# Sums by node in a two-layer graph network: f32 messages and marks in place of three bf16 parts

### What is the reference?

```python
def _L0_gnn_ref(x, edge_attr, ...):
    x_t = _mlp2(x, W1n, b1n, W2n, b2n)
    e_t = _mlp2(edge_attr, W1e, b1e, W2e, b2e)
    msgs = x_t[src] * e_t * dp_scale
    aggregated = jax.ops.segment_sum(msgs, dst, num_segments=num_nodes)
    out = x + aggregated * res_w
    ...                       # layer norm of out
def _L1_gnn_ref(x, edge_index, W, b):
    ...
    for _ in range(K):        # K = 2
        msgs = edge_weight[:, None] * h[col]
        h = jax.ops.segment_sum(msgs, row, num_segments=n)
    return h @ W.T + b
x = _layernorm(x + _L0_gnn_ref(...)); x = _layernorm(x + _L1_gnn_ref(x, ...))
```

### What does the change do?

Marks and messages stay f32. One matmul of 65 columns sums a tile and half of the marks, where there were three of 65, 64 and 64 columns in bf16. The five kinds of operations that made the parts, their semaphores and their waits go: seven copies of the high part a group, two subtractions, and the middle and low parts. A column of ones sits beside the messages, which are 65 wide now. The f32 marks lie where the parts were; VectorE waits for the sums of the group before the last, and TensorE for the messages themselves.

```diff
-        OH = sb("OH", [P, K, 2 * P], bf16)
+        OH = H_all[:, :, :].rearrange("p b f -> p (b f)").rearrange("p (k e) -> p k e", k=K)
...
-        iota_2 = sb("iota_2", [P, 2 * P], bf16)
+        iota_2 = sb("iota_2", [P, 2 * P])
...
                     for k in range(Q * s, Q * s + W_OF[s]):
                         for half in range(2):
-                            for t in range(3):
-                                w = width if t == 0 else D
-                                mm = nc.tensor.matmul(sums[:, q, half * width:half * width + w],
-                                                      OH[:, k, half * P:(half + 1) * P],
-                                                      parts[:, k, t, 0:w], start=False, stop=False)
+                            mm = nc.tensor.matmul(sums[:, q, half * width:(half + 1) * width],
+                                                  OH[:, k, half * P:(half + 1) * P],
+                                                  data[:, k, :], start=False, stop=False)
...
                 for s in range(S):
                     if (t := ahead(g, q, s + 2)) is not None:
                         add_bias(t[0], t[2])
-                    if s == 1:
-                        e.wait_ge(v2.done, g + 1)
-                    if s > 0:
-                        high_of_step(g, q, s - 1)
-                    if s == 3 and (t := group_before(i, g, q)) is not None:
-                        make_low(e, v2, t[0], msg[:, t[1], :, 0:D], parts_2[:, t[1]])
                     mark_same(g, q, s)
-                high_of_step(g, q, S - 1)
-                make_mid(e, v2, g, msg[:, q, :, 0:D], parts_2[:, q])
...
                 if (t := group_before(i, g, q)) is not None:
-                    e.wait_ge(v2.low, t[0] + 3)
-                    sum_by_node(e, v2, regs, *t, 0, parts_2[:, t[1]], D + 1)
+                    e.wait_ge(s_msg, through(step(t[0], S - 1)))
+                    sum_by_node(e, v2, regs, *t, 0, msg[:, t[1]], D + 1)
...
-                e.wait_ge(v2.low, g + 1)
+                e.wait_ge(v2.done, g + 1)
...
                 message(S - 1)
-                make_rest1(e, v2, g, msg[:, q, :, 0:D], parts_2[:, q])
                 if (t := group_before(i, g, q)) is not None:
                     mark_and_add(e, regs, *t, 0, dst_flat, tab, D + 1)
-                make_rest2(e, v2, g, msg[:, q, :, 0:D], parts_2[:, q])
```

More of the change, by code:

```diff
@@ L44, in gnn_two_layers @@
     R = IDS + 2
-    PW = D + 2
+    PW = D + 1
     Q = 4
@@ L91, in gnn_two_layers @@
         X = sb("X", [P, BP, D])
-        PARTS_W = 2 * K * 3 * PW // 2
         TAB_W = (B + 1) * (D + 1)
-        WORK_W = 2 * K * D + 2 * S * P
+        WORK_W = 2 * K * PW + 2 * S * P
         ROWS_W = 2 * K * D
@@ L109, in gnn_two_layers @@
         U = sb("U", [P, BP, D])
-        H_all = sb("H", [P, B + 1, D])
+        H_all = sb("H", [P, B + 2, D])
         H = H_all[:, 0:B, :]
         cell = sb("cell", [P, T], i32)
-        msg = work[:, 0:2 * K * D].rearrange("p (q k f) -> p q k f", q=2, k=K)
-        ea = work[:, 2 * K * D:WORK_W].rearrange("p (q s e) -> p q s e", q=2, s=S)
+        msg = work[:, 0:2 * K * PW].rearrange("p (q k f) -> p q k f", q=2, k=K)
+        ea = work[:, 2 * K * PW:WORK_W].rearrange("p (q s e) -> p q s e", q=2, s=S)
         eaT = sb("eaT", [P, 4, P])
@@ L183, in gnn_two_layers @@
         added = sb("added", [P, 2, 2, D])
-        dst_g = OH[:, :, :].rearrange("p k e -> p (k e)").bitcast(i32)
-        parts_2 = H_all[:, :, :].rearrange("p b f -> p (b f)")[:, 0:PARTS_W].bitcast(bf16)\
-            .rearrange("p (q k t f) -> p q k t f", q=2, k=K, t=3)
+        dst_g = sb("dst_g", [P, GE], i32)
         src_g = tab[:, GE:2 * GE].bitcast(i32)
@@ L286, in __init__ @@
             def __init__(self, tag):
[L287 to L291, removed]
                 self.done = sem(f"{tag}_group_summed")
@@ L373, in a_block @@
                                       "the ranges hold block numbers of the nodes of edges")
[L377 to L396, removed]
         def mark_and_add(e, regs, g, q, which, ids, table, width):
@@ L431, in add_last, with sum_by_node @@
                 .then_inc(s_added, 1)
-        def sum_by_node(e, v, regs, g, q, which, parts, width):
+        def sum_by_node(e, v, regs, g, q, which, data, width):
             seen, free = regs
@@ L747, in _ @@
             add_bias(0, 1)
[L748 to L754, removed]
             def edge_copies(i, g, q):
@@ L758, in edge_copies @@
                         add_bias(t[0], t[2])
-                    if s == 1:
-                        e.wait_ge(v2.done, g + 1)
-                    if s > 0:
-                        high_of_step(g, q, s - 1)
-                    if s == 3 and (t := group_before(i, g, q)) is not None:
-                        make_low(e, v2, t[0], msg[:, t[1], :, 0:D], parts_2[:, t[1]])
                     mark_same(g, q, s)
-                high_of_step(g, q, S - 1)
-                make_mid(e, v2, g, msg[:, q, :, 0:D], parts_2[:, q])
             over_groups(e, edge_copies, apart=1)
-            make_low(e, v2, G - 1, msg[:, 0, :, 0:D], parts_2[:, 0])
             def deviation(n):
@@ L909, in edge_network @@
                 if (t := group_before(i, g, q)) is not None:
-                    e.wait_ge(v2.low, t[0] + 3)
-                    sum_by_node(e, v2, regs, *t, 0, parts_2[:, t[1]], D + 1)
+                    e.wait_ge(s_msg, through(step(t[0], S - 1)))
+                    sum_by_node(e, v2, regs, *t, 0, msg[:, t[1]], D + 1)
             over_groups(e, edge_network, apart=1)
-            e.wait_ge(v2.low, G - 1 + 3)
-            sum_by_node(e, v2, regs, G - 1, 0, 0, parts_2[:, 0], D + 1)
+            e.wait_ge(s_msg, through(step(G - 1, S - 1)))
+            sum_by_node(e, v2, regs, G - 1, 0, 0, msg[:, 0], D + 1)
             def hop(h, seg, ig):
@@ L1085, in _ @@
                 e.wait_ge(s_digst[a], 16 * stores_to(a, N_DIGITS))
-            nc.vector.memset(parts_2[:, :, :, 0, D:PW], 1.0)
+            nc.vector.memset(msg[:, :, :, D:PW], 1.0)
             nc.vector.memset(left, 1.0).then_inc(s_lr, 1)
```

### What did one profiled run look like?

How to read it: one execution, slowest core, us unless ns; L and a number is a source line. 1 busy time by engine, 2 the same in 40 slices (tenths; PEclk the granted TensorE clock), 3 DMA queues, 4 the chain that set the end, 5 groups by cost and what they waited for, 6 DMA issues and landing times. The chain is left out here.

```text
span 15271.8 us, 163408 instructions
## 1 busy us (share of the span) xinstructions
PE 7058.3 (46%) x57426; PEld 5463.4 (36%) x57427; DVE 3849.7 (25%) x7667; ACT 3107.8 (20%) x3921; POOL 6742.6 (44%) x6540
## 2 busy tenths in 40 slices
PE   5455555555555555455455110000111159975996
PEld 3344333333333333333333010000000048855995
DVE  1432322222222222232223040000000024452443
ACT  1122111111111111111111000000000036533662
POOL 0544444444444444444444727777777730003000
PEclk9655555555555555555555555555555579877996
DMA  7332200000000000000000010000000035434651
GB/s 243 129 112 99 99 22 20 20 20 22 20 20 20 22 21 20 20 21 20 20 21 20 2 30 7 0 0 7 6 6 6 6 88 164 149 110 118 188 184 52
DMA packets 638397, 823.10 MB, mean 54 GB/s; under 512 B 275756, under 2 KB 501320, under 8 KB 637776
## 3 DMA queue, kind: packets, MB, share of 16 engines
q1 hardware_dynamic: 402720, 696.54, 14.3%
q0 software_dynamic: 208736, 115.45, 4.3%
q10 hardware_dynamic: 26826, 9.90, 0.3%
HBM read 596.07 MB, written 225.22 MB: 54 GB/s over the span
## 5 line engine op out<-in xcount | busy, mean ns | idle before, releaser
L651 POOL DMA_INDIRECT arena<-node_rows,idx x3125 | 3162.2, 1012 | 4432.4 <-DVE arena L1117 3197.4
L665 POOL DMA_INDIRECT counts<-weight,cell x3125 | 3310.1, 1059 | 964.6 <-issue 964.6
L448 PE MATMUL sums<-H,OH 128*128 128x64 bf16 (+1 forms) x20550 | 1719.3, 234 | 3802.9 <-issue 3349.2
L930 PE MATMUL bank<-arena 128*128 x20832 | 2214.5, 254 | 2723.7 <-DVE arena L1194 1392.1
L930 PEld LDWEIGHTS bank<-arena 128*128 128x128 bf16 x20832 | 1829.1, 101 | 2864.7 <-issue 2855.0
L448 PEld LDWEIGHTS sums<-H,OH 128*128 128x128 bf16 x20550 | 1225.6, 122 | 4296.9 <-issue 3818.3
L786 ACT ACTIVATE arena<-arena 128x1792 bf16<-128x1792 uint8 x868 | 1472.8, 1697 | 4483.0 <-remote 3298.0
L1194 DVE CAST arena<-arena 128x1792 bf16<-128x1792 uint8 x868 | 945.6, 1093 | 4340.5 <-remote 3256.7
L1107 DVE SCALAR_TENSOR_TENSOR hidden_v<-hidden_v 128x256 f32<-128x256 f32 x875 | 351.5, 403 | 4930.7 <-ACT hidden_v L743 4630.5
L743 ACT ACTIVATE hidden_v<-bank,b1e_c 128x256 f32<-128x256 f32 x875 | 400.2, 457 | 5795.1 <-PE bank L873 5401.7
L682 POOL DMA_INDIRECT arena<-hop_parts,node_of_row x248 | 234.7, 946 | 1704.4 <-DMA hop_parts<-arena 1623.4
(11 more groups left out here) (181 smaller groups left out, 4575.2 us busy)
## 6 DMA issues: line engine op xcount, KB each, us to landing
arena<-counts SPq DMA_DIRECT2D x1736, 224.0 KB
counts<-X SPq DMA_DIRECT2D x124, 1568.0 KB
arena<-in_edge_attr SPq DMA_DIRECT2D x125, 448.0 KB, 3.3
arena<-node_rows,idx POOLq DMA_INDIRECT x3125
counts<-weight,cell POOLq DMA_INDIRECT x3125
hop_parts<-arena ACTq DMA_DIRECT2D x2, 4704.0 KB, 19.4
digits<-H SPq DMA_DIRECT2D x12, 781.2 KB
X<-digits SPq DMA_DIRECT2D x250, 37.5 KB
```

What stands on the lines that cost most here:

```text
L448: mm = nc.tensor.matmul(sums[:, q, half * width:half * width + w], OH[:, k, half * P:(half + 1) * P], parts[:, k, t, 0:w], start=False, st ...
L651: e.indirect_dma_start(out=rows[:, q, k, :], out_offset=None, in_=node_rows, in_offset=bass.IndirectOffsetOnAxis(ap=idx[:, q, k:k + 1], ax ...
L665: e.indirect_dma_start(out=put_to, out_offset=bass.IndirectOffsetOnAxis(ap=cell[:, t:t + 1], axis=0), in_=weight[:, t:t + 1], in_offset=No ...
L930: mm = nc.tensor.matmul(o, ring[:, a, b, :], moving, start=False, stop=False)
```

### How fast was the old version?

| | before |
|---|---|
| median of 3 runs | 15268.44 us |
| the profiled execution | 15273.63 us |
| its span in the profile | 15271.8 us |
| TensorE matmul busy | 7058.3 us (46%) |
| VectorE, ScalarE busy | 3849.7 us (25%), 3107.8 us (20%) |
| GpSimd busy | 6742.6 us (44%) |
| mean granted TensorE clock | 0.592 |

### Did it help?

The edit cost 4.5% of the run time.

The changed kernel takes 15942.38 us (median of 8 runs, 15933.02 to 15951.65) against 15264.87 us before (8 runs, 15240.09 to 15283.2). The ratio is 1.0446, 95% interval 1.0434 to 1.0457: 677 us slower, outside the predicted range of 13,500 to 14,650 us.

What follows compares the result with a forecast made beforehand. TensorE, slowly fed during indirect transfers, was taken to bound the kernel to about 8,500 us. Savings of 1,160 and 110 us less 170 were put at 1,100, plus 100 for clock: 14,070 us, range 13,500 to 14,650.

Steps and rivals of the forecast that it cites:

- TensorE sets the pace: Up to about 8,500 us, TensorE bounds the groups: 44.6 us of slowly delivered sums, then a 20.6 us network.
- 200 instructions in place of 300 fit better into the slow delivery: In a visit's sums, 100 f32 records of 0.29 us, 29 us of work, replace 150 bf16 matmuls.
- a group becomes 53 to 55 us: Per group: 29 us sum, 20.6 network, some 3 marks; puts groups save 12 us each (1,160), first 28 some 4 (110).
- The operations that made the three bf16 parts: Work taken from VectorE and ScalarE matters less: only 1.8 us stand before the marks.
- Second visits: 17 visits without transfers to hide in, each about 20 us dearer, half of them perhaps: 170 us given back.
- A higher granted clock: Denser TensorE work might raise the clock above 0.5, saving up to 500 us; chance one in three, half credited: 100.
- The strongest way to the other side: Starved network still waits for the last transfer; groups keep 66 us, second visits cost 340 us: 15,600 us; slower 0.07.

Runs made afterwards that it cites:

- long bf16 matmuls: Kernel before with two bf16 products in place of three, each matmul fed 256 columns instead of 64: 14797.75 us against 15373.14 before.
- one half of the marks in f32: Changed kernel with only the matmuls of the first half of the marks, 50 recorded matmuls a visit: 14786.58 us against 15366.15 for the kernel before.

### Why was the prediction wrong?

The main cause of the 677 us is that an f32 matmul of the sums is recorded as two, and each costs more than the bf16 ones it stands for, both in TensorE's time (0.218 us a record against 0.058) and in how few come through while GpSimd's transfers run. A visit is one pass of the sums over a group's marks, 150 bf16 matmuls before and 50 f32 calls, 100 records, now; a group's first visit runs beside GpSimd's gathers and puts, a second visit after them. With the gathers left out a first visit takes 24.4 us in f32 and 10.2 us in bf16 (at a granted clock of 0.50 and 0.79). With them the slow stretch hides a part: first visits go from a median of 45.6 to 48.8 us in groups with puts, 457 us over 125 groups; 12 second visits, with nothing to hide in, go from 83 to 271 us together, 188 us; the work between visits adds 30. That is 675 of 677 us. The count alone is not to blame: with two bf16 products in place of three, so also 100 recorded matmuls a visit, the kernel took 14712.12 us, 0.9577 of before.

Point by point:

- That TensorE sets the pace and gets its work slowly while GpSimd's indirect transfers run was right. With the gathers left out the kernel before fell from 15366.15 to 10658.26 us, and the gaps that only "issue" ends were gone where no transfers ran.
- The step that failed is that 200 instructions in place of 300 fit better into the slow delivery. I took every record for the same load on it, and so let a visit end after 29 us. The traces show it otherwise. 16 us after a visit's start 59 f32 records are through and 103 bf16 ones were, with 41 and 47 to go; so far f32 is held almost by TensorE alone, as 61 come through without gathers. From 16 to 40 us, beside the transfers, 16 f32 records come through where 30 bf16 ones did, and the lead is gone. When the transfers have ended, 22 f32 records are left where 13 were, and they run off in 4.75 us where those took 0.89 (medians of 50 groups). That is 3.9 us, less 0.6 because this last run starts sooner than before: the 3.2 us of a visit.
- That a group becomes 53 to 55 us, 29 of them for the sum, with the network's start beside the transfers, followed from it and fell with it. A group with puts takes 69.6 us for 66.4. TensorE's own work was even less than I took, 0.218 us a record and not 0.29, but the visit still outlasts the transfers. The network never starts beside them; it did in the three runs with lighter visits (two bf16 products, long bf16 matmuls, one half of the marks in f32), where groups fell to 61.2 to 61.4 us.
- The operations that made the three bf16 parts were worth what I gave them, little: a subtraction of 1.8 us no longer stands before the marks, but the first matmul of a visit comes only 0.5 us sooner, 3.2 us after its start in place of 3.7. The marks start 1.0 us sooner, but in f32 they take longer, 7.87 us in place of 5.08 for a group, and the sums wait for the first four of them.
- Second visits: I wrote 17 of them, but 137 visits of 125 groups leave 12. Each became 15.7 us dearer, where I had taken half of 20. The two errors nearly cancel, 188 us against 170; that the term comes near is luck.
- A higher granted clock, given one chance in three, did not come. The changed kernel's profile has no clock events in that stage, but the network's records take 461 ns as at the lower level before, and of ten executions those that show a mean clock of 0.58 take the same time as those that show 0.97. Without gathers the clock stayed at 0.50 with TensorE 94% busy. The change even lost a little: the kernel before ran nine networks at the higher level, which saved it some 55 us.
- The strongest way to the other side, at 15,600 us with a chance of 0.07, named the right shape: the network waits for the last transfer. It held the group at 66 us, though, and had no room for the records left at the end; they made it 69.6.

The length of an f32 record fits the Trainium skill, "TensorE: Matmul & The Clock Gate", section on the weight-path modes: fast weight load is on for 128 weights only where the type isn't FP32. The traces agree with it: with 16 message columns in place of 65 an f32 record still took 0.217 us, while bf16 records with the same 128 weights took 0.058 us. No run here changes the mode alone, so that it is the reason is not shown.

Open remain two things. What in TensorE's path is slow while GpSimd's indirect transfers run: single records come at multiples of 0.7 us, but no row names the cause, and none of the runs touched it. And what lets fewer f32 records through there: bf16 matmuls of 256 columns, 0.14 us each, came through 90 in 12.5 us, so a busy TensorE alone doesn't explain it, but a bf16 record of the full 0.22 us wasn't measured.

### What carries over to other kernels?

Where an engine idles with "issue" beside another engine's transfers, its idle time is not free room: count what comes through in it for each kind of instruction, before swapping kinds, and ask what will be left when the transfers end. Price an f32 matmul with new weights by its records in the trace, two a call and here 0.218 us each, with 16 columns as with 65, against the bf16 products it replaces (three at 0.058 us). Look at the iterations that meet no transfers: in them the bare price shows, 7 against 22.6 us, before any run of the change.

### What did the runs show of the hardware?

- Indirect transfers issued by GpSimd slow whatever TensorE is to do next, the sums or the network. Taking away the gathers took the kernel before from 66.4 to 27.2 us a group with puts, some 7 us of it by a higher clock, though all transfers together move but 20 GB/s in that stretch. Even six puts alone left three short gaps in a bf16 visit; an f32 visit beside them had none.
- With gathers left out, f32 sums at 94% busy left the granted clock at 0.50 for the whole stage; bf16 sums in the same place, at 80% busy, brought 0.79 from 1,000 to 2,000 us. The Trainium skill, "TensorE: Matmul & The Clock Gate", Part 1, has the clock rise once TensorE has been busy for a while; the bf16 run agrees, the f32 run doesn't, and no run shows why.
- With f32 weights of 128x128, 16 and 65 columns cost the same, 0.217 and 0.218 us a record at the lower clock level.
- A page's clock can be empty rather than full: 1.0 through a stage whose records last as long as at 0.51. The durations of a form that both kernels share tell, and so does a second execution: 0.577 and 0.972 stand beside the same time.
